# Two sequences per core: the second one's first layer norm runs inside the first one's last attention stripe, two weight sources load behind the rotary tables, and GpSimd's bias additions change order

**Profile.** The page is one execution under the profiler, slowest core; times in us unless marked ns, Lnnn a source line. Parts: engine busy times, 40 slices in busy tenths (PEclk is TensorE's granted clock), DMA queues, the critical chain, the costliest instruction groups (busy, mean ns, idle before and its releaser), DMA issues.

```text
span 2478.1 us, 46286 instructions; the slowest of 8 cores (2463.4 to 2478.1 us)
## 1 busy us (share of the span) xinstructions
PE 2221.9 (90%) x16152; PEld 1096.6 (44%) x16152; DVE 1354.2 (55%) x1763; ACT 1350.8 (55%) x1467; POOL 505.2 (20%) x584
## 2 busy tenths in 40 slices
PE   3599999999898998999956899999987899899997
PEld 2245555554344443444424455555533444444443
DVE  7227766765328663243345566766644877323335
ACT  4149999999932333112206699999997233312220
POOL 5067800001005442211122000000000544211112
PEclk9799999999999999999988999999999999999998
DMA  8744320005312211011144201000040312101111
GB/s 188 122 142 140 123 46 19 16 18 104 81 77 77 77 60 68 18 52 52 52 106 146 56 19 39 19 19 19 18 108 6 140 69 77 40 30 52 52 60 69
DMA packets 65182, 165.56 MB, mean 67 GB/s; under 512 B 13122, under 2 KB 33602, under 8 KB 63044
## 3 DMA queue, kind: packets, MB, share of 16 engines
q1 hardware_dynamic: 48628, 117.50, 13.7%
q0 software_dynamic: 14032, 43.52, 8.6%
q10 hardware_dynamic: 2304, 1.58, 0.2%
HBM read 131.09 MB, written 39.85 MB: 69 GB/s over the span
## 4 chain that ended last, share of the span: by engine, by line
PE 80%; DVE 10%; issue 4%; DMA 3%; ACT 2%; SPq 0%; POOL 0%; ACTq 0%; DVEq 0%; POOLq 0%
PE ps L456 39%; PE ps L571 30%; PE ps L559 9%; PE ps L460 1%; DVE arena L837 1%; DVE arena L834 1%; DMA tabscr<-arena 1%; DMA arena<-x 1%; DVE bnst L814 1%; DMA arena<-tabscr 1%; DVE arena L948 1%; ACT arena L1086 1%; ACT arena L1180 0%; DVE arena L943 0%; DVE arena L942 0%
## 5 line engine op out<-in xcount | busy, mean ns | idle before, releaser
L456 PE MATMUL ps<-arena 128*128 128x512 bf16 (+1 forms) x5136 | 1142.7, 380 | 80.4 <-DVE arena L908 28.3
L1137 ACT ACTIVATE arena<-ps 128x1024 bf16<-128x1024 f32 x1024 | 998.3, 1025 | 87.9 <-PE ps L559 48.8
L571 PE MATMUL ps<-arena 64*128 64x512 bf16 (+1 forms) x7296 | 906.5, 358 | 19.3 <-DVE arena L943 12.2
L456 PEld LDWEIGHTS ps<-arena 128*128 128x128 bf16 x5136 | 467.2, 99 | 607.8 <-issue 127.4
L571 PEld LDWEIGHTS ps<-arena 64*128 64x128 bf16 x7296 | 392.8, 94 | 389.5 <-issue 245.3
L559 PE MATMUL ps<-arena 64*128 64x512 bf16 x2048 | 410.9, 383 | 28.8 <-ACT arena L1137 17.1
L300 POOL TENSOR_SCALAR rstd<-mv 128x1 f32<-128x1 f32 x128 | 31.2, 243 | 1003.3 <-DVE mv L818 1002.7
L948 DVE RECIPROCAL arena<-arena 128x512 f32<-128x512 f32 x64 | 214.6, 3353 | 6.6
L1086 ACT ACTIVATE arena<-ps 128x1024 bf16<-128x1024 bf16 x96 | 98.3, 1024 | 216.9 <-PE ps L460 216.7
L559 PEld LDWEIGHTS ps<-arena 64*128 64x128 bf16 x2048 | 121.8, 94 | 165.8 <-issue 103.2
L814 DVE BATCH_NORM_STATS2 bnst<-arena 128x6 f32<-128x512 f32 x256 | 164.4, 684 | 44.9 <-DMA arena<-x 30.2
(11 more groups left out here) (96 smaller groups left out, 1443.3 us busy)
## 6 DMA issues: line engine op xcount, KB each, us to landing
arena<-x SPq DMA_DIRECT2D x64, 512.0 KB, 4.8
xscr<-arena SPq DMA_DIRECT2D x32, 512.0 KB, 2.6
arena<-xscr SPq DMA_DIRECT2D x32, 512.0 KB, 3.3
out<-arena SPq DMA_DIRECT2D x32, 512.0 KB, 2.6
arena<-arena SPq DMA_DIRECT2D x464, 32.0 KB, 1.9
arena<-wqkv_a POOLq DMA_DIRECT2D x7, 1536.0 KB, 11.9
arena<-aexp POOLq DMA_DIRECT2D x32, 256.0 KB, 3.1
arena<-bexp POOLq DMA_DIRECT2D x32, 256.0 KB, 3.4
```

The costliest lines, as they stand in the source:

```text
L456: return t.matmul(out, lhsT, rhs, start=(c == 0), stop=(c == last), skip_group_check=True)
L571: i = t.matmul(banks[w], l_[hf * 64:hf * 64 + 64, :], r_[hf * 64:hf * 64 + 64, :], start=start, stop=stop, tile_position=(hf * 64, 0), ski ...
L1137: c.activation(out=bv(O_P + (k % 6) * 2048, 1024), in_=ps[:, b * 512:(b + 2) * 512], func=AF.Exp, scale=0.125).then_inc(sem["ex"], 1)
```

**Starting point.**

| what | before |
| --- | --- |
| time, median of 3 runs | 2477.94 us (2477.39 to 2638.05) |
| the profiled execution: time / span of its slowest core | 2479.66 us / 2478.1 us |
| spans of the 8 cores | 2463.4 to 2478.1 us, granted clock 0.967 to 0.971 |
| busy: TensorE, VectorE, ScalarE, GpSimd | 2221.9, 1354.2, 1350.8, 505.2 us |
| chain that ended last, by engine | TensorE 80%, VectorE 10%, issue 4%, DMA 3%, ScalarE 2% |
| first rope on VectorE, sequence 1 | at 107.07 us, 39.05 us idle before it, released by DMA arena<-tabscr |
| products of the two sources on TensorE | 27.22 us from 136.24 us |
| stage 2, 745 to 988 us: TensorE, VectorE busy of 243 us | 222.91, 156.62 us |
| stage 3, 1221 to 1264 us: TensorE, VectorE, ScalarE, GpSimd busy of 43 us | 42.18, 22.96, 5.13, 9.44 us |
| six ropes on VectorE, sequence 2 | from 1354.72 to 1378.96 us |
| first scores of attention a, sequence 2 | at 1379.19 us |

**Computes.**

```python
x = x + attn_a(layernorm(x))   # 16 heads of 64, rotary q and k, softmax, wo
x = x + ffn(layernorm(x))      # W_real, W_imag from small factors (tensor train)
x = x + attn_b(layernorm(x))   # one head of 1024; scores * decay mask, softmax, Wproj
x = x + ffn(layernorm(x))

q = rope(xn @ w_q.T); k = rope(xn @ w_k.T); v = xn @ w_v.T          # attn_a
y = softmax(q @ k.T / 8) @ v @ w_o.T

q, k, v = split(xn @ Wqkv + bqkv)                                   # attn_b
p = softmax((q @ k.T / 32) * mask)   # mask: gamma**(i-j) or 0 in a diagonal block of 128, else 1
y = p @ v @ Wproj + bproj

re = xr @ W_real.T - xi @ W_imag.T; im = xr @ W_imag.T + xi @ W_real.T   # ffn
```

**Change tried.** For the second sequence the x loads (now on ScalarE's queue, six slots in the region of attention b's queries) start in stripe 3 of 4, and the statistics, deviations, norms and 14 of the 16 transposes stand inside the last stripe; values and ropes follow without a fence. In the first sequence GpSimd issues the loads of wp_b, wv_b and weight group 1 only when the tables have landed, with a semaphore for each quarter of wv_b. In stage 2 the addition `pa` stands ahead of `pb`. The core of the diff:

```diff
             for q in range(SEQ):
                 if q:
-                    load_group(0)
+
+                    g_.wait_ge(sem["fm"], 32 * q)
+                    g_.wait_ge(sem["avm"], 16 * q)
                 value_ones()
                 if q:
+                    g_.wait_ge(sem["tp1"], 32)
                     load_group(1)
-                for i in range(NT):
+                for i in range(0 if q else NT):
                     deviation1(i)
 
-                    if q == 0 and i == 3:
+                    if q == 0 and i == 1:
                         g_.dma_start(out=bv(O_W, 4096), in_=wqkv_a[0, :, 0:4096]).then_inc(sem["wg0"], 16)
-                    if q == 0 and i == 7:
-                        load_mat(O_YQ + 16384, wp_b, "pwp")
-                    if q == 0 and i == 10:
-                        for k in range(4):
-                            g_.dma_start(out=AP(ar, O_YQ // 2 + k * 256, [[ARENA // 2, 128], [1024, 8], [1, 256]]),
-                                         in_=AP(wv_b.tensor, k * 256, [[8192, 128], [1024, 8], [1, 256]])).then_inc(sem["pwv"], 16)
-                    if q == 0 and i == 13:
-                        load_group(1)
+                if q == 0:
+
+                    g_.wait_ge(sem["tabl"], 16 * 8)
+                    load_mat(O_YQ + 16384, wp_b, "pwp")
+                    for k in range(4):
+                        g_.dma_start(out=AP(ar, O_YQ // 2 + k * 256, [[ARENA // 2, 128], [1024, 8], [1, 256]]),
+                                     in_=AP(wv_b.tensor, k * 256, [[8192, 128], [1024, 8], [1, 256]])).then_inc(sem[f"pwv{k}"], 16)
+                    load_group(1)
...
                 for i in range(NT + 2):
                     if i < NT:
                         deviation(0, i % 2).then_inc(sem["rsa"], 1)
+
+                    if i < NT:
+                        x_ = fv(XSLOT[i % 4], 1024)
+                        g_.wait_ge(sem["nma"], 32 * q + i + 1)
+                        g_.tensor_tensor(out=x_, in0=x_, in1=browf, op=ALU.add).then_inc(sem["pa"], 1)
                     if i >= 2:
                         x_ = fv(XSLOT[(i - 2) % 4], 1024)
                         g_.wait_ge(sem["nmb"], 16 * q + i - 1)
                         g_.tensor_tensor(out=x_, in0=x_, in1=browb, op=ALU.add).then_inc(sem["pb"], 1)
-                    if i < NT:
-                        x_ = fv(XSLOT[i % 4], 1024)
-                        g_.wait_ge(sem["nma"], 48 * q + 16 + i + 1)
-                        g_.tensor_tensor(out=x_, in0=x_, in1=browf, op=ALU.add).then_inc(sem["pa"], 1)
                     if 1 <= i <= NT:
...
+
+                more = q + 1 < SEQ
+                if more:
+                    load_group(0)
                 for i in range(NT):
+                    if more and i == 12:
+                        for k in range(4):
+                            deviation1(k)
+                    ahead = ((4, 5, 6), (7, 8, 9), (10, 11, 12, 13), (14, 15))[i - 12] if more and i >= 12 else ()
                     deviation(0, i % 2).then_inc(sem["rsa"], 1)
+                    if ahead and i < 15:
+                        deviation1(ahead[0])
                     x_ = fv(XSLOTB[i % 5], 1024)
-                    g_.wait_ge(sem["nma"], 48 * q + 32 + i + 1)
+                    g_.wait_ge(sem["nma"], 32 * q + 16 + i + 1)
                     g_.tensor_tensor(out=x_, in0=x_, in1=browf, op=ALU.add).then_inc(sem["pa"], 1)
-                fence()
+                    for k in ahead[1 if i < 15 else 0:]:
+                        deviation1(k)
...
+            def first_transposes(q, i, b):
+                t.wait_ge(sem["nm1"], 16 * q + i + 1)
+                if q or i >= 2:
+                    t.wait_ge(sem["te1"], 16 * q + (i if q else i - 1))
+                for c in range(8):
+                    m = t.transpose(bankb(b)[:, c * 128:(c + 1) * 128], bv(xh_first(q, i) + c * 256, 128), identb[:, :])
+                m.then_inc(sem["tp1"], 1)
+
+            def first_values(q, u):
+
+                if u >= 2:
+                    t.wait_ge(sem["va"], 8 * q + u - 1)
+                b = (2 if q else 0) + u % 2
+                values_a(0, 2 * u, b, 0)
+                values_a(0, 2 * u + 1, b, 1).then_inc(sem["vf"], 1)
+
+            def first_rope(q, j):
+                k = n.up("qm")
+                if j >= 2:
+                    t.wait_ge(sem["rpm"], k - 2)
+                if q and j == 1:
+                    t.wait_ge(sem["xf"], 32 * q)
+                for ab in range(2):
+                    for c in range(8):
+                        i = half_rope(0, j, ab, ((7, 6), (4, 5))[(j + q) % 2][ab], c)
+                i.then_inc(sem["qm"], 1)
...
+                if q == 0:
+                    t.wait_ge(sem["wv0"], 16)
+                    for i in range(NT):
+                        first_transposes(0, i, 4 + i % 2)
+                        if i % 2 and i >= 3:
+                            t.wait_ge(sem["te1"], i - 1)
+                            first_values(0, i // 2 - 1)
+                    t.wait_ge(sem["te1"], 16)
+                    first_values(0, 7)
+                    t.wait_ge(sem["wg0"], 16 * n.up("wg0"))
+                    for j in range(NPRE):
+                        first_rope(0, j)
                 else:
...
+
+                    t.wait_ge(sem["wg0"], 16 * n.up("wg0"))
+                    t.wait_ge(sem["x3"], 16)
+                    first_rope(1, 0)
+                    first_transposes(1, 14, 0)
+                    first_values(1, 0)
+                    first_transposes(1, 15, 0)
+                    first_values(1, 1)
+                    for j in range(1, NPRE):
+                        if j == 3:
+                            t.wait_ge(sem["te1"], 32)
+                        first_rope(1, j)
+                        for u in ((2,), (3,), (4,), (5, 6), (7,))[j - 1]:
+                            first_values(1, u)
...
                     for u in range(16):
-                        if u == 0:
-                            t.wait_ge(sem["pwv"], 64)
+                        if u % 4 == 0:
+                            t.wait_ge(sem[f"pwv{u // 4}"], 16)
                         if u >= 2:
                             t.wait_ge(sem["pcv"], u - 1)
                         weight_product(O_YQ, O_YQ + 16384, u, 2 + u % 2).then_inc(sem["pcm"], 1)
...
+                            if q + 1 < SEQ and s == 3 and kt in (6, 10, 14):
+
+                                k = 3 * qt + kt // 4 - 1
+                                if k == 0:
+                                    t.wait_ge(sem["eb"], q * 64 + 63)
+                                first_transposes(q + 1, k, 0)
                         m.then_inc(sem["avm"], 1)
                         if qt < 3:
                             tail(i, u % 2)
+                if q + 1 < SEQ:
+                    first_transposes(q + 1, 12, 0)
                 tail(15, u % 2)
+                if q + 1 < SEQ:
+                    first_transposes(q + 1, 13, 0)
                 tail(16, u % 2)
                 tail(17, u % 2)
-                fence()
...
+            def stats1(q, i):
+
+                if q:
+                    v.wait_ge(sem[f"xe{i % 6}"], 16 * n.up(f"xe{i % 6}"))
+                else:
+                    v.wait_ge(sem[f"xl{i % 7}"], 16 * n.up(f"xl{i % 7}"))
+                if i >= 4:
+                    v.wait_ge(sem["nm1"], 16 * q + i - 3)
+                r = i % 4
+                for h in range(2):
+                    v.bn_stats(out=bnst1[:, r * 12 + h * 6:r * 12 + h * 6 + 6],
+                               in_=x_first(q, i)[:, h * 512:(h + 1) * 512]).then_inc(sem["bn"], 1)
+                v.wait_ge(sem["bn"], n.up("bn", 2))
+                v.bn_aggr(out=mv1[:, 2 * r:2 * r + 2], in_=bnst1[:, r * 12:r * 12 + 12]).then_inc(sem["st1"], 1)
...
+
+                    v.wait_ge(sem["pa"], 32 * q)
                 for j in range(NPRE):
-                    rope(j, *((7, 6), (4, 5))[j % 2])
+                    rope(j, *((7, 6), (4, 5))[(j + q) % 2], O_STG2 if q else O_STG)
...
                 for s in range(4):
+                    if more and s == 3:
+                        for k in range(4):
+                            stats1(q + 1, k)
...
                         v.wait_ge(sem["x3"], 16 * q + i + 1)
                         stats(x_, 0, i % 2)
+                        ahead = ((4, 5, 6), (7, 8, 9), (10, 11, 12, 13), ())[qt] if more and s == 3 else ()
+                        if ahead:
+                            stats1(q + 1, ahead[0])
                         if i >= 2:
-                            v.wait_ge(sem["tpa"], 48 * q + 32 + i - 1)
+                            v.wait_ge(sem["tpa"], 32 * q + 16 + i - 1)
                         norm(x_, 0, i % 2, i % 2)
                         if qt < 3 and i >= 2:
                             add_ffn(i - 2)
+                        for k in ahead[1:]:
+                            stats1(q + 1, k)
                 sum_b(14)
                 add_ffn(13)
```

(137 more changed lines are left out.)

80 lines of the change are left out of this document (24 added, 56 removed).

**Forecast.** TensorE, carrying 80% of the chain, was taken to wait for something else in three places. Minus 45 (join), minus 26 (start) and minus 18 (stage 2) sum to minus 89: 2389 us, 8 in 10 between 2358 and 2426.

**Effect.** New time over old: 0.9713, so faster.

The changed kernel took 2406.92 us (median, 2403.5 to 2498.32), against 2477.66 us before: ratio 0.9713, 95% interval 0.9691 to 0.9735.

A forecast was written before the change was run, and what follows sets the result against it.

The forecast's parts named there:

- The join: Between the sequences: scores some 55 us after the stripe's passes instead of 115, 15 us paid inside; net minus 45.
- the sum: Whole kernel: the three places together give minus 89 us, 2389 us.
- The start: Start of sequence 1: ropes begin near 73 us instead of 107, sources stream under them; minus 26 of possible 34.
- GpSimd's order: Stage 2: norm alone takes 0.81 us, not 2.76; TensorE regains about half of 20 us waiting per sequence; minus 18.
- The feared end: Last stripe: transposes' waits mostly show, costing about 70 us where the join gave 60; shuffles eat the start; near 2485 us.

The follow-up runs named there:

- first timing: The changed kernel against the kernel before, as first measured: 2406.92 us against 2477.66 us, ratio 0.9713.
- second timing: The changed kernel, unaltered, measured again beside the follow-up runs: 2385.9 to 2389.2 us against about 2480.9 us before, ratio 0.9627.

**Why the prediction was right, and where its terms were not.**

The main cause of the gain is the place of the second sequence's loads and norms: with that part alone the kernel took 2430.4 to 2432.5 us instead of about 2480 (ratio 0.98), and the stretch from attention b to the first scores of sequence 2 fell from 398.9 to 353.9 us.

- **The join, forecast minus 45 us: right in size and in mechanism.** The forecast was 55 us from the stripe's last pass to the first scores and about 15 us paid inside the stripe. Measured: 53.8 us, and 15.8 us for three passes (46.8 against 31.0). Of the 15.8 us, 8.1 are waits of TensorE: VectorE's extra statistics stand in its order ahead of the deviation, the norm follows on ScalarE, and only behind the norm does ScalarE empty the bank that the next transposes need. About 4 us are the nine sets of transposes of these passes, 0.45 us each, and the remaining 3.6 us or so go with a granted clock of 0.93 there, against 1.00 before. Removing the fence between the sequences was the small part: put back alone, it cost 2.5 us. What the new order of the ropes and values behind the stripe adds was not tried by itself.
- **The end of the program was not in the sum.** The same lines that took the join away removed the fence behind sequence 2. From the last addition of VectorE to the end it is 3.2 us instead of 8.5, and attention b to the end went from 311.2 to 305.6 us. That the fence does this was not tried by itself.
- **The start, forecast minus 26 us: mis-sized, 9 to 12 us.** The forecast was that the ropes begin near 73 us instead of 107, and this held nearly: 75 to 77 us on all cores, against 100 to 107, with the tables all landed by 69.60 us. What failed is the step that the sources (two weight matrices of attention b) then stream under the ropes at a cost of 8 us. The ropes waited for their shuffles, up to 11 us at a time, and took 31 to 39 us instead of 24 to 25, and the products of the sources, which ScalarE could not empty until the last rope's rows were issued, came with them. With the second source moved behind the ropes, the ropes took 24 to 28 us, but the products waited 10 to 13 us for that source, and the kernel was no faster. In both orders a transfer held the start; that no third order does better is not shown. The forecast spoke of one queue for tables, shuffles and sources; the program issues the sources from GpSimd and the others from SyncE and ScalarE, which the profile counts as different queues over the same 16 DMA engines.
- **GpSimd's order, forecast minus 18 us: mis-sized, minus 27.** The forecast was that the norm, no longer beside GpSimd's addition, takes 0.81 instead of 2.76 us, and that TensorE regains about half of 20 us of idle time per sequence. With the order alone changed the kernel gained 26 us (ratio 0.9894), and the norm took 0.81 us, so the mechanism was right, and the half was too: in the whole of stage 2 TensorE's idle time fell from 22.3 to 11.8 us. Of its nine waits for VectorE's FFN addition, 11.9 us, one of 1.5 us is left; four for ScalarE, 6 us, stay. What the sum put at nothing is TensorE's busy time, which fell as well, from 224.5 to 221.5 us for the same 1210 matmuls. Part of that is the clock: before, behind the longest of those waits (3.2 us), the granted clock was 0.59 in the mean over 3.6 us on this core, and every core had such a stretch in sequence 1; now it is 1.00 through this stage on all cores of the first timing and on six of eight in the second. With the order alone changed, the two cores that kept such a stretch took 1.8 us longer than the others, so some 1 us is not accounted for.
- **The sum, minus 89 us, met minus 92** (2480.9 to 2389.2 in the second timing), because the missed start (14 to 17 us short) was paid by stage 2 (9 more), by the end (5 more) and by the spread of the cores: the medians of the stretches add up to minus 86 us in the second timing, but the time is that of the slowest core, which lay 9 us above the median core before (2478.1 and 2468.7 us) and 3 us above it in the second timing. That it was right is partly luck in the terms.
- **The first timing, minus 71 us,** lost some 20 us in attention a of sequence 2, on cores of one die at a granted clock of 0.81 (560.6 to 565.8 us instead of about 540). The changed kernel run again did not show it in its profile, nor did the kernel with the join alone and the one with the second source behind the ropes, which enter this attention without a rest too, so the change doesn't cost it each time. What set it off, and whether the change makes it more frequent, is open.
- **The feared end:** the prediction gave a price of 70 us to transposes that stand in the stripe behind the chain of statistics, deviation and norm. The chain is there, and shows as the 8.1 us of waiting in three passes: four of the nine sets of transposes waited. In the program's order the norms run two tiles ahead of the transposes that need them; that this kept the price low is argued, not tried.

**What to carry to other kernels.**

Work that waits for loads at a boundary between two like problems can be moved into the last stretch of the first, even where that stretch already fills TensorE: here 62 us behind the boundary were bought with 17 us inside it. Before moving a load to free a transfer, add up what must have landed by the point that ends the phase; here, reordering the same bytes turned a start of the ropes that was some 28 us earlier into a start of attention that was 9 to 12 us earlier. Two small additions of another engine can cost more by when they run than by how long: changing only their order gave 26 us. And when waits go, look at the time of the work as well: TensorE's same matmuls took 3 us less in stage 2 of sequence 1 when fewer waits stood before them.

**What the runs showed of the hardware.**

- The 0.81 is neither 1.2 GHz nor 2.4 GHz (0.50 and 1.00 in these rows): in the profiled execution of the first timing it set in on all four cores of one die 14 to 16 us behind the entry into attention a and lasted to between 1475 and 1478 us, some 160 us, while the other die stayed at 1.00. TensorE was as busy from 1490 to 1610 us, at 1.00 (119.89 of 120 us), as within the stretch (120.00 of 120), and all cores of the kernel before and of the second timing ran the same attention without it. In two other executions of the first timing only two cores of a die were longer: 2400.8 to 2404.3 us, against 2374.1 to 2383.3 us for the other two. The Trainium skill, "TensorE: Matmul & The Clock Gate", part 1, describes a limit of 13/16 (0.81) that takes a whole die and holds while the load lasts. The level and, in the profiled execution, the die agree with the trace; the rest does not.
- A time that fits a theory is no proof when the disturbance may simply be absent: a kernel that made TensorE rest for some 32 us ahead of attention a of sequence 2 took 2415.4 to 2419.6 us, as forecast from the theory that the rest prevents the 0.81, but the changed kernel's second timing and a kernel with later source loads had no rest and no 0.81 in their profiles either.
- VectorE's additions with one operand in PSUM took 1.22 and 1.23 us beside GpSimd's addition in stage 2 of the changed kernel, about the mean of the first of them before (1.217 us), while the norm, from SBUF to SBUF, took 2.76 us beside such an addition and 0.81 us without.
